# A four-layer cross-attention and mixture-of-experts kernel: the last attention starts after two of its four batches, and one layer norm's rows are written by ScalarE

### What does this kernel compute?

```python
x = x + L1_ffn(_layernorm(x), ...)         # 8 routed experts and a shared one
x = x + L2_xattn(_layernorm(x), ctx, ...)
x = x + L2_ffn(_layernorm(x), ...)         # sparse: out = g0 * row + g1 * row
x = x + L3_xattn(_layernorm(x), ctx, ...)
x = x + L3_ffn(_layernorm(x), ...)

def L3_xattn(h, ctx):                      # h is already normalised once
    q = _rope(_layernorm(h, gamma, beta) @ Wq.T, cos, sin)
    attended = softmax(q @ k.T + bias) @ v @ Wout.T + b_out
    gate = sigmoid(attended @ Wgate.T + b_gate)
    return gate * attended + (1.0 - gate) * h
```

### What was edited?

Second layer: each group's rows for its feed-forward's norm come from ScalarE as `X * rstd + (-mean * rstd)`; GpSimd makes the shift, VectorE no longer writes these rows. Last attention: a head handles groups 0 and 1 up to their projections and adds the expert rows of groups 0 to 2; the rest of groups 2 and 3 (with group 3's addition) is issued inside units 0 to 9. GpSimd's once-normalised rows come one tile per unit, behind that unit's shift.

```diff
@@ norm_stage
+                    if on_scalar:                      # tag == "L1f"
+                        nc.vector.tensor_scalar(minus_mean[:, c], mv[:, c, 0], -1.0, None, ALU.mult).then_inc(v_step, st.one())
...
                 def apply(g):
+                    if on_scalar:
+                        return
...
+                if on_scalar:
+                    p.wait_ge(rstd_ready.sem, rstd_ready.at(g + 1))
+                    nc.gpsimd.tensor_tensor(shift[:, c], minus_mean[:, c], rstd[:, 0, c], ALU.mult).then_inc(shift_ready.sem, 1)
+
+            def scalar_apply(a, g):
+                a.wait_ge(shift_ready.sem, shift_ready.at(g + 1))
                 for t in range(TG * g, TG * g + TG):
...
+                    nc.scalar.activation(xn[:, t, :], X[:, t, :], ACT.Identity, scale=rstd[:, 0, t:t + 1], bias=shift[:, t:t + 1])\
+                        .then_inc(xn_ready.sem, 1)
@@ attention_stage
+                if own and u in own["project_at"]:
+                    uses += [("q", 2 * own["project_at"][u]), ("q", 2 * own["project_at"][u] + 1)]
...
+                    if own and u in own["project_at"]:
+                        n = own["project_at"][u]
+                        for i in (2 * n, 2 * n + 1):
+                            wait_for_bank(pe, ("q", i))
+                            own["project"](pe, i, bank_of(("q", i)))
...
                 for t in range(NT):
+                    if sets == 1:
+                        shift(t)
                     if tag == "L3x":
                         p.wait_ge(plain_ready.sem, plain_ready.at(t + 1))
                         nc.gpsimd.tensor_tensor(X[:, t, :], X[:, t, :], xn[:, t, :], ALU.add).then_inc(residual.sem, 1)
-                    if sets == 1:
-                        shift(t)
+                        if t + 1 < NT:
+                            own["pool_plain"](p, t + 1)
@@ single_stage, scalar
                     if b + 1 < B:
                         exps(b + 1)
+                    if b:
+                        after_nm["scalar_apply"](a, b - 1)
@@ building the stages, layer 3
-                    add(nm)
-                    add(pj)
+                    def own_vector(v, st, u, bank_of, ff=ff, nm=nm, pj=pj):
+                        statistics, apply = nm["vector_functions"](v, st)
+                        if u == 0:
+                            pj["lower"](v, 1)
+                            statistics(2)
+                        if u == 1:
+                            apply(2)
+                        if u == 2:
+                            ff["combine"](v, st, 3)
+                        if u == 3:
+                            statistics(3)
+                        if u in (5, 9):
+                            pj["lower"](v, u // 4 + 1)
+                        if u == 5:
+                            apply(3)
+
+                    def own_start(v, u, bank_of, pj=pj):
+                        if u in (4, 8):
+                            pj["rotate"](v, u // 4 + 1, [bank_of(("q", u // 2 + 2 + s)) for s in range(2)])
+
+                    own = dict(start=own_start, group_at={2: 2, 6: 3}, project_at={3: 2, 7: 3}, scalar_at={4: 2, 8: 3}, power_at={1: 2, 4: 3}, vector=own_vector,
...
+                    def tensor_head(pe, nm=nm, pj=pj):
+                        for g in range(2):
+                            nm["transpose_group"](pe, g)
+                            pj["tensor_group"](pe, g)
+
+                    def vector_head(v, st, ff=ff, nm=nm, pj=pj):
+                        statistics, apply = nm["vector_functions"](v, st)
+                        ff["combine"](v, st, 0)
+                        statistics(0)
+                        ff["combine"](v, st, 1)
+                        apply(0)
+                        statistics(1)
+                        ff["combine"](v, st, 2)
+                        apply(1)
+                        pj["rotate"](v, 0, (4, 5))
+                        pj["lower"](v, 0)
+                        pj["rotate"](v, 1, (4, 5))
...
```

More of the change, by code:

```diff
@@ L511, in norm_stage @@
             upper_ready = sem("x_upper", NG) if upper is not None else None
+            on_scalar = tag == "L1f"
+            shift_ready = sem("minus_mean_by_rstd", NG if on_scalar else 0)
+            minus_mean, shift = scales[:, 0, :], scales[:, 1, :]
             bank = 6 if before == "ffn" else 0 if tag == "L1f" else 4
@@ L582, in pool_group, with pool_plain @@
                                         mhalf[:, 0:n * TG].rearrange("p (n t) -> p n t", n=n), ALU.pow).then_inc(rstd_ready.sem, 1)
-            def pool_plain(p, g):
-                p.wait_ge(rstd_ready.sem, rstd_ready.at(g + 1))
-                for t in range(TG * g, TG * g + TG):
-                    nc.gpsimd.tensor_scalar(xn[:, t, :], X[:, t, :], mv[:, t, 0:1], rstd[:, 0, t:t + 1], ALU.subtract, ALU.mult)\
-                        .then_inc(plain_ready.sem, 1)
+                if on_scalar:
[3 more added lines that the diff above has]
+                a.wait_ge(shift_ready.sem, shift_ready.at(g + 1))
+                for t in range(TG * g, TG * g + TG):
+                    nc.scalar.activation(xn[:, t, :], X[:, t, :], ACT.Identity, scale=rstd[:, 0, t:t + 1], bias=shift[:, t:t + 1])\
+                        .then_inc(xn_ready.sem, 1)
+            def pool_plain(p, t):
+                p.wait_ge(rstd_ready.sem, rstd_ready.at(t // TG + 1))
+                nc.gpsimd.tensor_scalar(xn[:, t, :], X[:, t, :], mv[:, t, 0:1], rstd[:, 0, t:t + 1], ALU.subtract, ALU.mult)\
+                    .then_inc(plain_ready.sem, 1)
             def pool(p, st):
@@ L592, in pool @@
                     pool_group(p, g)
-                    if twice:
-                        pool_plain(p, g)
             def transpose_group(pe, g, at=None):
@@ L628, in scalar @@
                 for g in range(NG):
+                    if on_scalar and g == NG - 1:
+                        scalar_apply(a, g)
                     scalar_group(a, g)
-            return dict(scalar_group=scalar_group, vector=vector, vector_functions=vector_functions, pool=pool, tensor=tensor, scalar=scalar, ready=xT_ready, upper_ready=upper_ready, xn_ready=xn_ready,
+            return dict(scalar_apply=scalar_apply, scalar_group=scalar_group, vector=vector, vector_functions=vector_functions, pool=pool, tensor=tensor, scalar=scalar, ready=xT_ready, upper_ready=upper_ready, xn_ready=xn_ready,
                         vector_tile=vector_tile, vector_statistics=vector_statistics, vector_apply=vector_apply, vector_staggered=vector_staggered, pool_group=pool_group,
-                        plain_ready=plain_ready,
+                        plain_ready=plain_ready, pool_plain=pool_plain,
                         transpose_group=transpose_group)
@@ L689, in proj_stage @@
                 return dict(tensor_group=tensor_group, scalar_group=scalar_group, vector_group=vector_group, ready=q_used, per=2)
[L691 to L714, removed]
@@ L715, in proj_stage, with project, scalar_upper @@
-            return dict(tensor=tensor, scalar=scalar, vector=vector, ready=q_ready, per=1)
+            def project(pe, i, at):
+                pe.wait_ge(xT_ready.sem, xT_ready.at(i // 2 + 1))
+                nc.tensor.matmul(PS[:, at, :], pc(ws[i % 2]), xnT[:, i // 2 * 512:i // 2 * 512 + 512],
+                                 start=True, stop=True).then_inc(q_psum.sem, 1)
+            def scalar_upper(a, g):
+                c = slice(g * 512, g * 512 + 512)
+                a.wait_ge(q_sum.sem, q_sum.at(g + 1))
+                nc.scalar.activation(x_up[:, c], qb[:, c], ACT.Copy).then_inc(q_up.sem, 1)
@@ new lines, in lower, with rotate @@
+            def lower(v, g):
+                c = slice(g * 512, g * 512 + 512)
+                v.wait_ge(q_up.sem, q_up.at(g + 1))
+                nc.vector.tensor_tensor(x_low[:, c], qb[:, c], x_up[:, c].bitcast(F32), ALU.subtract)\
+                    .then_inc(q_ready.sem, 1)
+            def rotate(v, g, banks):
+                c = slice(g * 512, g * 512 + 512)
+                v.wait_ge(q_psum.sem, q_psum.at(2 * g + 1))
+                nc.vector.tensor_tensor(qa[:, c], PS[:, banks[0], :], pc("cos"), ALU.mult).then_inc(q_used.sem, 1)
+                v.wait_ge(q_psum.sem, q_psum.at(2 * g + 2))
+                nc.vector.tensor_tensor(qb[:, c], PS[:, banks[1], :], pc("sin"), ALU.mult).then_inc(q_used.sem, 1)
+                v.wait_ge(q_used.sem, q_used.at(2 * g + 2))
+                nc.vector.tensor_tensor(qb[:, c], qa[:, c], qb[:, c], ALU.add).then_inc(q_sum.sem, 1)
@@ L718, in projections_tensor @@
+            return dict(tensor_group=tensor_group, project=project, scalar_upper=scalar_upper, lower=lower, rotate=rotate,
+                        used=q_used, ready=q_ready, per=1)
         def projections_tensor(pe, nm, pj):
@@ L812, in wait_for_bank @@
                 free = {"exps": pT_ready, "rows": route and route["rows_read"], "logits": route and route["logits_read"],
```

(56 more changed lines are left out.)

### Where does the old version spend its time?

The page is one execution under the profiler, slowest core; times in us unless marked ns, Lnnn a source line. Parts: engine busy times, 40 slices in busy tenths (PEclk is TensorE's granted clock), DMA queues, the critical chain, the costliest instruction groups (busy, mean ns, idle before and its releaser), DMA issues. The chain is left out here.

```text
span 1174.4 us, 20608 instructions
## 1 busy us (share of the span) xinstructions
PE 959.9 (82%) x7766; PEld 810.7 (69%) x7766; DVE 624.6 (53%) x1715; ACT 550.5 (47%) x1053; POOL 391.8 (33%) x382
## 2 busy tenths in 40 slices
PE   4888999999997999977888883989258876299992
PEld 3565789999977899955665653989126654288882
DVE  7875421111157433377888765445377775444443
ACT  2665444444442443445676551756226652155552
POOL 4543200100012100510101335446545447545552
PEclk9999899999995899998999895899668996599997
DMA  9999930000000000000000002766200001445543
GB/s 347 169 170 169 170 91 1 2 1 1 1 1 1 1 1 1 1 1 1 2 2 1 19 19 88 215 188 185 76 1 1 1 1 39 129 152 177 169 153 108
DMA packets 70577, 83.83 MB, mean 71 GB/s; under 512 B 5297, under 2 KB 57528, under 8 KB 70352
## 3 DMA queue, kind: packets, MB, share of 16 engines
q1 hardware_dynamic: 64336, 71.98, 26.6%
q0 software_dynamic: 4992, 8.45, 2.1%
q10 hardware_dynamic: 1152, 2.10, 0.5%
HBM read 52.15 MB, written 32.18 MB: 72 GB/s over the span
## 5 line engine op out<-in xcount | busy, mean ns | idle before, releaser
L2254 ACT ACTIVATE hT<-PS,par 128x512 f32<-128x512 f32 x200 | 137.1, 688 | 179.5 <-PE PS L2202 177.9
L2294 DVE SCALAR_TENSOR_TENSOR X<-PS,wts,X 128x128 f32<-128x128 f32 x272 | 76.6, 344 | 227.2 <-PE PS L2214 227.2
L1066 ACT ACTIVATE hT<-PS 116x512 f32<-116x512 f32 (+1 forms) x192 | 101.9, 560 | 96.9 <-PE PS L847 95.8
L847 PE MATMUL PS<-par,score 128*116 128x128 f32 x704 | 110.4, 295 | 22.2 <-DVE oc L972 10.4
L2214 PEld LDWEIGHTS PS<-regA,hT 128*128 128x128 f32 x1024 | 119.2, 192 | 2.8
L2214 PE MATMUL PS<-regA,hT 128*128 128x128 f32 x1024 | 119.4, 275 | 0.0
L847 PEld LDWEIGHTS PS<-par,score 128*116 128x116 f32 x704 | 82.0, 144 | 38.8 <-issue 28.2
L1134 POOL TENSOR_TENSOR score<-score,mx 128x1232 f32<-128x1232 f32 x32 | 72.0, 2251 | 100.0 <-DVE mx L952 99.9
L1965 PE MATMUL PS<-q_up,halves 128*112 128x256 f32 (+1 forms) x276 | 85.6, 310 | 8.8 <-DVE hT L2077 8.7
L2200 PE MATMUL PS<-x_up,w_halves 128*128 128x512 f32 x200 | 86.8, 434 | 0.0
L1043 ACT ACTIVATE score<-score 128x1232 f32<-128x1232 f32 x64 | 78.3, 1223 | 13.2 <-POOL score L1134 10.9
(11 more groups left out here) (308 smaller groups left out, 2018.8 us busy)
## 6 DMA issues: line engine op xcount, KB each, us to landing
regA<-L3f_w SPq DMA_DIRECT2D x23, 704.0 KB, 4.2
regB<-L2f_w SPq DMA_DIRECT2D x23, 578.0 KB, 3.9
L2f_sorted_x<-empty_row SPq DMA_DIRECT2D x8, 1161.0 KB, 22.4
L3f_sorted_x<-empty_row SPq DMA_DIRECT2D x8, 1161.0 KB, 21.8
regA<-L0f_w SPq DMA_DIRECT2D x4, 768.0 KB, 16.5
regA<-L2f_sorted_x SPq DMA_DIRECT2D x23, 129.0 KB, 3.7
regB<-L3f_sorted_x SPq DMA_DIRECT2D x23, 129.0 KB, 4.1
par<-params SPq DMA_DIRECT2D x1, 2450.0 KB, 13.3
```

Of the source, the lines that this page charges most:

```text
L847: last = nc.tensor.transpose(PS[0:BW, bank_of(("exps", 3 * u + i)), (j % 4) * P:(j % 4) * P + P], exps_of(u)[:, first:first + BW], ident)
L1066: nc.scalar.activation(hT[0:BW, u % 2, i, 0:width], PS[0:BW, bank, 0:width], ACT.Copy).then_inc(pT_ready.sem, 1)
L2254: nc.scalar.activation(hT[:, n % 2, k, :], PS[:, i % 4, :], c["act"], bias=pc(f"{tag}_b1")[:, col:col + 1]).then_inc(h_ready.sem, 1)
```

### How long did it take before?

| what | before |
|---|---|
| median of 3 runs | 1178.14 us (1174.22 to 1179.15) |
| profiled execution: own time, span | 1176.24 us, 1174.4 us |
| busy: PE, PEld, VectorE (DVE), ScalarE (ACT), GpSimd (POOL) | 82%, 69%, 53%, 47%, 33% |

### What happened to the run time?

Run time went down by 0.51%.

The changed kernel takes 1168.43 us (median of 11 runs, 1166.47 to 1171.01) against 1174.58 us for the kernel before (11 runs, 1171.71 to 1181.62): a ratio of 0.9949, 95% interval 0.9930 to 0.9967. It is 6.15 us (0.51%) faster; 0.5% lies inside the interval.

The account below looks back on a forecast made before the run. A chain of small steps ahead of the last attention was taken as the bound. Head 18 us less 8 to 9 inside units, net about 9.5, plus second layer 3.5: 13 off 1178 gives 1165 us, range 1157 to 1173.

Parts of the forecast that it names:

- the forecast half per cent: Whole kernel: faster by over 0.5% was given chance 0.86, within 0.5% 0.10, slower 0.04.
- The head: Ahead of the last attention's first unit: first bias addition some 18 us after the start instead of 36.4, about 18 us back.
- The second layer: Second layer's norm rows: VectorE loses 1.11 us for each of three groups, the last group's 3.01 go to ScalarE; about 3.5 us.
- TensorE's added products: Last attention's units: two groups' projections and transposes add 4 to 5 us to TensorE's program, nearly all on the path.
- VectorE's moved work: Last attention's units: about 14 us over ten units with 2.4 us idle in 10, most fitting; 8 to 9 us for all returns.
- a wait for the handed-round banks: Last attention's units 4 and 8: the banks wait for rotations; counted within the 8 to 9 us that return inside the units.
- GpSimd's own moved rows: Last attention's units: GpSimd's once-normalised rows fit its idle half; no separate cost given.
- The way to the other side: Last attention: VectorE's additions delay exponentials, ten units grow over 2 us each, TensorE at half clock; 1186 us, slower 0.04.

Follow-up runs that it names:

- all of it light: Changed kernel with groups 2 and 3's norm work in the head, row-number copy at unit 6, projections and two of three rotation operations 64 columns wide: 1167.55 us.

### Why was the prediction right in its time and wrong in its sum?

The measured 1168.43 us lie in the forecast range, and the kernel is faster by 0.51%, just past the forecast half per cent, which lies inside the interval (0.33 to 0.70%). But 13 us were to come off and 6.15 did. That the forecast of 1165 us lies only 3.4 from the measured time is in part luck: the sum was taken off 1178 us, the median of three runs, and over eleven runs the kernel before takes 1174.58. From there the same 13 us lead to 1161.6, 6.8 us under the measured time. The high start hid half of the miss.

**The head.** The stretch ahead of the last attention's first unit was to give back 18 us by leaving out two groups' rounds. Up to the first unit's bias addition it gives 19.3 (36.4 us before, 17.1 after). Right.

**The second layer.** Moving the norm's rows from VectorE to ScalarE was to bring 3.5 us. With this part undone the kernel took 1171.68 instead of 1168.43 us, with overlapping intervals, and that layer's stretch is 1.5 to 3.6 us shorter in the traces that have the part. The size agrees as far as this allows; the granted clock was higher there too (0.62 to 0.70 instead of 0.56 and 0.57), which the sum didn't have. Of VectorE's rows it counted three groups at 1.11 us each; the third took 1.72.

**TensorE's added products.** They were to cost 4 to 5 us, nearly all on the path. In the trace two pairs of projections took 1.98 us each, two sets of transposes 0.66 and, at the low clock, 1.07: 5.7 us in all, and TensorE's busy time between the exponentials of tile 0 and tile 9 grew by 6.2. Cutting the four projections to an eighth of their columns took 2.6 us off that stretch, about what their passes lost, and 3.4 off the time. They are on the path, as forecast; the term was 1 to 2 us too small.

**VectorE's moved work: the step that failed.** About 14 us of it were to fit mostly into VectorE's idle 2.4 of 10 us, so that all growth of the attention's units (one for each of 16 tiles) came to 8 or 9 us, some 4 of them beside TensorE's products. From tile 0's exponential to tile 9's the units took 12.9 us more (62.35 against 49.43). The main cause of the small gain is this return of 12.9 of the head's 19.3 us: 6.2 us are TensorE's busy time and 6.9 its longer waits for VectorE, while its other idle time stayed at about 4. The parts, by what single cuts took off in one trace each: 4.1 us for the statistics and rows of two groups and the addition of one (put back into the head), 2.6 for the wide projections, 1.9 in the one step where a small copy moved. With all three cut and the rotations narrowed, 9.7 of the 12.9 us were gone. The prediction named a wait for the handed-round banks, but only for the rotations in units 4 and 8, and the sum over VectorE's idle time was the wrong measure. TensorE's transposes and projections wait until VectorE has read the weighted values out of one of two banks, and that reading stands in VectorE's program behind everything put into the unit ahead. In the nine steps the waits for it were 1.5 us before and 8.4 after; with the statistics, rows and addition back in the head they fell to 5.0, with all of it light to 3.3. VectorE had about 1.2 us idle in a unit (4.05 of 5.23 us busy), and the pieces came mostly in lumps of 2 to 4 us in single units: in the steps from tile 1 to 2, 2 to 3 and 5 to 6 it was busy 4.98 of 5.19, 6.39 of 6.67 and 6.90 of 7.12 us. Nor was the total 14 us: its busy time in this stretch grew by 16.4, where 13.0 had been idle.

**A collision that the sum left out.** The copy of the row numbers took 0.19 us before, and 2.19 us where the change put it, behind the maximum, when GpSimd's shift of 2.25 us (it subtracts the maximum) has just begun; away from the shift it took 0.18 us, and the unit fell from 7.12 to 5.23 us. The first of the moved subtractions took 2.21 us instead of 0.69 beside another shift, and four normalised rows of group 2 2.15 us instead of the 1.11 that those of group 3 took with no shift running. The Trainium skill, "SBUF — State Buffer", section "Who interferes with whom", says that VectorE's copies and casts contend with GpSimd in a two-port mode, where whoever issues first holds a shared port pair for the whole instruction, and that VectorE operations with two SBUF inputs contend with a GpSimd instruction that reads SBUF. The trace agrees, with 2.19 us beside the shift and 0.18 away from it; in which mode the copy ran no run here shows. GpSimd's own moved rows did fit, as forecast: with the rest made light, units with such a row and little else moved take 5.23 to 5.24 us as before.

**The way to the other side.** Late exponentials and half the clock were to cost over 2 us a unit at worst. Some of this came: four units grew by 1.7 us or more, and two later units, which carry nothing moved but GpSimd's rows, took 8.20 and 7.48 us instead of 6.74 and 6.14 while the granted clock was low. Windows of the changed kernel in that stretch (PE, PEld, DVE, ACT, POOL, clock, DMA):

```profile
936.00:940.00 4.00, 2.40 (x42) 1.89 (x34) 3.31 (x14) 1.84 (x4) 4.00 (x4) 1.00 0.00 0
940.00:944.00 4.00, 3.66 (x12) 2.24 (x10) 3.40 (x8) 1.61 (x4) 1.40 (x2) 0.53 0.01 4
944.00:948.00 4.00, 4.00 (x43) 2.97 (x42) 1.72 (x4) 2.12 (x4) 2.96 (x3) 0.62 0.00 0
```

TensorE is busy 2.40 of 4 us, and in the next two windows the granted clock is 0.53 and 0.62, near the 1.2 GHz level for most of the time. In the kernel before a window of 2.19 busy us at 944 to 948 had no such fall behind it, and with all of the moved work light there was none either; which pause brings one down was not settled.

**What stays open.** Head, units and second layer add up to 19.3 - 12.9 - 0.6 + 3.6 = 9.4 us in the two traces (0.6 us are lost from tile 9 to 15). Their spans differ by 5.4 us, and 6.15 us are measured. The missing 4 us stand in stretches that the change leaves as they were: 0.4 ahead of the second layer's exponentials, 2.5 between that layer's feed-forward and the last attention's head (456.4 us before, 458.9 after), 1.0 behind tile 15's exponential. The middle one takes 455.2 to 460.7 us over the traces of all seven kernels, so single executions differ there by more than what is missing; whether any of it belongs to the change can't be told from one trace each.

### What carries over to other kernels?

Work moved off a serial head into a loop doesn't become free by the receiving engine's having idle time: ask which buffer the loop's other engine waits for, and compare each moved piece with the receiving engine's idle time in the one unit that takes it (here lumps of 2 to 4 us against 1.2). Finer pieces in more units were not tried. Give each piece its place by what runs beside it: a copy of 0.2 us cost a unit 1.9 us beside a 2.25 us GpSimd operation, and 0.3 when moved two units on, away from it. Price such a change by the loop's period with and without the piece, not by busy shares.

### What did the runs show of the hardware?

VectorE's cast of 128x32 numbers took 2.19 us in the changed kernel (and 2.19 us again with the norms in the head, 1.64 us with narrow projections), each time until GpSimd's shift ended, and 0.18 us elsewhere (0.19 in the kernel before). GpSimd's own rows stretched too: 1.23 us instead of 0.79 for one tile beside VectorE's rotation, in the kernel with narrow projections. In every profiled execution TensorE's clock fell to half for some microseconds between the exponentials of tile 1 and tile 15, in different units: the step from tile 7 to 8 took 9.26 us with such a fall in the changed kernel (granted clock 0.82 in the step) and 8.01 without one (1.00) when the copy of the row numbers had been moved.
